# Two-score exponentials, two roots on GpSimd and a bias in the residual, in a fused two-layer transformer

**Trace summary.** The page is one execution under the profiler, slowest core; times in us unless marked ns, Lnnn a source line. Parts: engine busy times, 40 slices in busy tenths (PEclk is TensorE's granted clock), DMA queues, the critical chain, the costliest instruction groups (busy, mean ns, idle before and its releaser), DMA issues.

```text
span 898.2 us, 17965 instructions
## 1 busy us (share of the span) xinstructions
PE 747.3 (83%) x6360; PEld 432.8 (48%) x6360; DVE 643.6 (72%) x1537; ACT 516.8 (58%) x1096; POOL 378.9 (42%) x612
## 2 busy tenths in 40 slices
PE   1966899889898988888889967787988988878996
PEld 1744645445554545335556743433434443345664
DVE  8875686767768686563776587789888788856443
ACT  2466565747476565454455654676777666554554
POOL 7413144546364641234454552223442433163654
PEclk9968979998999988589999996999889797798999
DMA  9004433223030321000000472325524540000111
GB/s 262 8 1 83 72 109 72 64 61 78 1 77 13 67 59 19 2 1 1 1 1 1 78 110 88 76 39 84 76 52 55 91 75 3 1 1 16 31 31 46
DMA packets 64857, 45.12 MB, mean 50 GB/s; under 512 B 9600, under 2 KB 63456, under 8 KB 64768
## 3 DMA queue, kind: packets, MB, share of 16 engines
q1 hardware_dynamic: 64768, 43.97, 24.7%
HBM read 30.34 MB, written 13.43 MB: 49 GB/s over the span
## 4 chain that ended last, share of the span: by engine, by line
PE 34%; issue 19%; DVE 19%; POOL 8%; ACT 6%; DMA 4%; SPq 3%; POOLq 0%; DVEq 0%; ACTq 0%
PE bank L932 5%; PE bank L1440 4%; POOL r L1742 4%; DVE pr L1112 4%; PE bank L915 4%; PE bank L885 4%; SPq L1195 3%; PE bank L953 3%; PE bank L831 3%; DVE rden L1123 2%; PE bank L249 2%; DMA ks<-bounce 2%; PE bank L865 2%; PE bank L1455 2%; DVE nd L1120 2%
## 5 line engine op out<-in xcount | busy, mean ns | idle before, releaser
L915 PE MATMUL bank<-qs,ks 114*128 114x328 f16 (+1 forms) x512 | 156.6, 336 | 23.9 <-DVE pr L1112 10.9
L932 PE MATMUL bank<-pr,vp 82*32 82x164 f32 x2048 | 138.5, 347 | 12.4 <-ACT pr L1011 11.9
L1008 ACT ACTIVATE pr<-bank 82x328 f32<-82x328 f32 x256 | 107.0, 437 | 70.6 <-PE bank L915 68.0
L1086 DVE TENSOR_REDUCE mx<-bank 82x3 f32<-82x492 f32 (+1 forms) x192 | 112.2, 600 | 49.1 <-PE bank L865 48.1
L1112 DVE TENSOR_SCALAR pr<-bank 82x328 f32<-82x328 f32 x256 | 113.2, 482 | 24.1 <-PE bank L915 23.9
L1167 POOL TENSOR_TENSOR ol<-on,oh 128x164 f16<-128x164 f32 x64 | 32.1, 501 | 220.4 <-ACT oh L1045 220.4
L1011 ACT ACTIVATE pr<-pr 82x1312 f32<-82x1312 f32 x64 | 82.9, 1295 | 37.0 <-DVE pr L1112 36.8
L915 PEld LDWEIGHTS bank<-qs,ks 114*128 114x128 f16 (+1 forms) x512 | 48.4, 102 | 80.1 <-DVE pr L1112 25.7
L865 PE MATMUL bank<-ks,qs 112*128 112x164 f16 x512 | 74.1, 253 | 13.6 <-DVE mx L1086 9.2
L932 PEld LDWEIGHTS bank<-pr,vp 82*32 82x32 f32 x2048 | 42.8, 114 | 87.3 <-issue 55.9
L1123 DVE RECIPROCAL rden<-nd 128x164 f32<-128x164 f32 x64 | 75.4, 1178 | 2.2
(11 more groups left out here) (228 smaller groups left out, 1617.7 us busy)
## 6 DMA issues: line engine op xcount, KB each, us to landing
qs<-bounce SPq DMA_DIRECT2D x112, 82.0 KB, 3.2
ks<-bounce SPq DMA_DIRECT2D x112, 82.0 KB, 3.9
bounce<-qkh SPq DMA_DIRECT2D x32, 164.0 KB, 2.4
bounce<-qkl SPq DMA_DIRECT2D x32, 164.0 KB, 2.8
out<-r SPq DMA_DIRECT2D x8, 320.0 KB
r<-in_txt SPq DMA_DIRECT2D x4, 512.0 KB, 9.9
r<-in_L_ffn_w SPq DMA_DIRECT2D x2, 1024.0 KB, 7.9
xs<-in_x SPq DMA_DIRECT2D x3, 576.0 KB, 7.4
```

The lines of the kernel that those rows point to most:

```text
L915: pe.matmul(self.score_bank(i, g)[:, 0:T].rearrange("p (h q) -> p h q", h=2), ks_flat[par][0:self.KX, k0:k0 + P], qs_pair[par][0:self.KX, ...
L932: m = pe.matmul(self.avb[c][32 * jj:32 * jj + 32, hh * S:(hh + 1) * S], vp[par][:, bb, kt, c * JJ + jj, hh, :], pr[:, t % PR, jj, hh * S:( ...
L1008: act.activation(pr[:, t % PR, jj, :], self.score_bank(i, g)[0:SH, 0:T], ACT.Exp, scale=DH ** -0.5).then_inc(s["ex"], 1)
L1086: v.tensor_reduce(mx[:, bb, qt, 8 * hh + p0:8 * hh + p0 + n], self.maxb[u % 2][0:SH, 0:n * S].rearrange("p (h k) -> p h k", h=n), AX.X, AL ...
```

**Old kernel.**

| | before |
|---|---|
| median of three runs | 901.87 us (901.24 to 905.17) |
| the profiled execution's own time | 899.96 us |
| its span in the profile | 898.2 us |
| TensorE matmul busy | 747.3 us (83%) |
| VectorE busy | 643.6 us (72%) |
| ScalarE busy | 516.8 us (58%) |
| GpSimd busy | 378.9 us (42%) |

**Task.**

```python
h = h + gated(_layernorm(h))                 # L0_ffn
# _L1_attn_ref(x = _layernorm(h)):
xn = _layernorm(x, ln_gamma, ln_beta)
Q, K, V = (heads of xn @ Wq.T, xn @ Wk.T, xn @ Wv.T)   # 16 heads of 16
scores = einsum('bhqd,bhkd->bhqk', Q, K) * (Hd ** -0.5 * 0.5)
scores = clip(scores, -10.0, 10.0)
attn = softmax(scores)
out = einsum('bhqk,bhkd->bhqd', attn, V) @ Wo.T + bo
return x + 0.1 * out
# then
h = h + _L1_attn_ref(_layernorm(h))          # x inside is the normalised h
h = h + plain(_layernorm(h))                 # L1_ffn, follows the residual
```

**Modification.** In the second attention ScalarE takes the exponential after every second score, of two scores; the weighing waits for both parts. The scaled bias `bo01` is added to the residual by ScalarE ahead of time (tiles 0 to 4 during the gated layer, 5 to 7 during tiles 1 to 3 of the attention), and VectorE adds 0.1 times the projection's bank to it, in place of the copy by ScalarE and the addition of that copy. The three Newton steps and the widening for the gated layer's last two tiles go to GpSimd, with `ve`, `rstd` and `t` in SBUF in place of a bank, so that the bank is free once `ve` is read; the steps of tile 0 at which the norms' parts stand are moved. The queries' and keys' steps of tile 0 are spread over 18 to 24.

```diff
@@ -231,6 +231,23 @@
                 root_guess(v, self.w["ve"][:, w], self.w["rstd"][:, w], self.s["ln_root"])
+
+            def pool_steps(self, p, n, half):
+
+                s, both = self.s, lambda buf: buf[:, :].rearrange("p (f j) -> p f j", f=2)
+                x, r, t = both(self.w["ve"]), both(self.w["rstd"]), both(self.w["t"])
+                for k in range(3):
+                    done = self.NR * n + 1 + 3 * k
+                    p.wait_ge(s["ln_root"], done)
+                    p.tensor_tensor(t, x, r, ALU.mult).then_inc(s["ln_root"], 1)
+                    p.wait_ge(s["ln_root"], done + 1)
+                    p.tensor_tensor(t, t, r, ALU.mult).then_inc(s["ln_root"], 1)
+                    p.wait_ge(s["ln_root"], done + 2)
+                    p.tensor_tensor(t, t, three_halves[:, :].unsqueeze(1).to_broadcast([P, 2, SH]), ALU.add).then_inc(half, 1)
+                    p.wait_ge(half, 3 * (n + 2 - NT) + k + 1)
+                    p.tensor_tensor(r, r, t, ALU.mult).then_inc(s["ln_root"], 1)
+                for f in range(2):
+                    self.wide(p, n, f)
...
@@ -919,7 +935,7 @@
                 if hh == 0:
-                    pe.wait_ge(s["ex"], NS * i + 4 * t + 4 if self.first else 8 * i + t + 1)
+                    pe.wait_ge(s["ex"], NS * i + 4 * t + 4 if self.first else 16 * i + 2 * t + 2)
                     if t % 4 == 0:
@@ -946,7 +962,7 @@
                 pe.wait_ge(s["olo"], 4 * l + 4)
-                claim(pe, 1 - k, s["h" if self.first else "up"], 2 * l + k + 1)
+                claim(pe, 1 - k, s["h"], 2 * l + k + 1)
                 n = 0
@@ -1006,9 +1022,9 @@
                     act.activation(pr[:, t % PR, jj, :], self.score_bank(i, g)[0:SH, 0:T], ACT.Exp, scale=DH ** -0.5).then_inc(s["ex"], 1)
-                elif jj == 3:
+                elif jj % 2:
                     act.wait_ge(s["cl"], NS * i + g + 1)
-                    act.activation(pr[:, t % PR, :, :], pr[:, t % PR, :, :], ACT.Exp).then_inc(s["ex"], 1)
+                    act.activation(pr[:, t % PR, jj - 1:jj + 1, :], pr[:, t % PR, jj - 1:jj + 1, :], ACT.Exp).then_inc(s["ex"], 1)
@@ -1029,12 +1045,13 @@
-            def update1(self, act, l, k):
-                s = self.s
-                act.wait_ge(s["pj"], 2 * l + k + 1)
-                if l:
-                    act.wait_ge(s["h"], 2 * l)
-                act.activation(upd[:, k, :], bank[1 - k][:, 0:T], ACT.Identity, scale=0.1, bias=bo01[:, k:k + 1]).then_inc(s["up"], 1)
+            def bias(self, act, l):
+
+                act.wait_ge(self.before.s["ln_res"], l + 1)
+                if l == 0:
+                    act.wait_ge(self.s["bo"], 1)
+                for k in range(KD):
+                    act.activation(hT[:, k, tile_cols(l)], hT[:, k, tile_cols(l)], ACT.Identity, bias=bo01[:, k:k + 1]).then_inc(self.s["bias"], 1)
@@ -1140,8 +1157,10 @@
                 else:
-                    v.wait_ge(s["up"], 2 * l + k + 1)
-                    v.tensor_tensor(hT[:, k, tile_cols(l)], hT[:, k, tile_cols(l)], upd[:, k, :], ALU.add).then_inc(s["h"], 1)
+                    v.wait_ge(s["bias"], 2 * l + 2)
+                    v.wait_ge(s["pj"], 2 * l + k + 1)
+                    v.scalar_tensor_tensor(out=hT[:, k, tile_cols(l)], in0=bank[1 - k][:, 0:T], scalar=0.1, in1=hT[:, k, tile_cols(l)],
+                                           op0=ALU.mult, op1=ALU.add).then_inc(s["h"], 1)
@@ -1211,7 +1230,7 @@
                 if i == 0:
-                    return dict(QK=(20, 20, 20, 20), HIGH=(24, 25, 26, 27), VAL=26)
+                    return dict(QK=(18, 20, 22, 24), HIGH=(20, 22, 24, 26), VAL=26)
                 return dict(QK=(1, 10, 18, 25), HIGH=(4, 13, 21, 28), VAL=6)
@@ -1268,8 +1287,8 @@
                     self.ln.act_hi(act, i - 2)
-                if not self.first and i and g in (12, 13):
-                    self.update1(act, l, g - 12)
+                if not self.first and i in (1, 2, 3) and g == 13:
+                    self.bias(act, i + 4)
                 if has_a and g in w["HIGH"]:
@@ -1384,9 +1403,10 @@
                 self.att = att
-                self.s = semaphores("w_in", "cast", "turn", "wt", "up", "act", "hid", "hh", "hl", "dn", "h")
+                self.s = semaphores("w_in", "cast", "turn", "wt", "up", "act", "hid", "hh", "hl", "dn", "h", "half")
                 work = lnw | {"ve": bank[0][:, SH:3 * SH], "last": bank[0][:, SH:3 * SH], "t": bank[0][:, 3 * SH:5 * SH]}
                 self.ln = Norm(bank[0], True, twice=True, work=work, back=bank[1], before=att.ln, xc=[lnw["xc"], xc2])
+                self.tail = Norm(bank[0], True, twice=True, s=self.ln.s, back=bank[1], before=att.ln, xc=[lnw["xc"], xc2])
@@ -1462,7 +1482,10 @@
             def norm_var(self, pe, l):
-                claim(pe, 0, self.ln.s["ln_root"], self.ln.NR * (l + 1))
+                if l < NT - 2:
+                    claim(pe, 0, self.ln.s["ln_root"], self.ln.NR * (l + 1))
+                else:
+                    claim(pe, 0, self.ln.s["ln_ve"], l + 1)
                 self.ln.pe_var(pe, l)
@@ -1536,6 +1559,10 @@
                 self.ln.steps(v, l, range(0, 1))
+
+            def root_tail(self, v, l):
+                self.tail.dve_ve(v, l)
+                self.tail.dve_guess(v, l)
@@ -1834,17 +1861,17 @@
                                 ffn0.norm_var(pe, LAST - 1)
-                            if g == 5:
+                            if g == 7:
                                 ffn0.norm_mean(pe, LAST)
-                            if g == 8:
+                            if g == 12:
                                 ffn0.norm_back(pe, LAST - 1)
-                            if g == 10:
+                            if g == 13:
+                                ffn0.norm_var(pe, LAST)
+                            if g == 14:
                                 ffn0.norm_back2(pe, LAST - 1)
-                            if g == 11:
-                                ffn0.norm_var(pe, LAST)
-                            if g == 16:
+                            if g == 25:
                                 ffn0.norm_back(pe, LAST)
-                            if g == 18:
+                            if g == 30:
                                 ffn0.norm_back2(pe, LAST)
@@ -1917,6 +1944,8 @@
                             att0.ln.act_square(act, LAST)
+                        if i >= 3 and m == 3:
+                            att1.bias(act, i - 3)
                         if (i, m) == (2, 1):
@@ -1930,9 +1959,6 @@
                 for i in range(NT):
-                    if i == 1:
-                        act.wait_ge(ffn0.ln.s["ln_res"], NT)
-                        act.wait_ge(att1.s["bo"], 1)
                     for g in range(NS):
@@ -1940,11 +1966,11 @@
                                 ffn0.affine_hi(act, LAST - 2)
-                            if g == 6:
+                            if g == 8:
                                 ffn0.ln.act_square(act, LAST)
-                            if g == 11:
+                            if g == 15:
                                 ffn0.affine_hi(act, LAST - 1)
-                            if g == 19:
+                            if g == 31:
                                 ffn0.affine_hi(act, LAST)
@@ -1961,8 +1987,6 @@
                             att1.high_out(act, LAST, 3)
-                        if i == 0 and m in (6, 7):
-                            att1.update1(act, LAST, m - 6)
                         if (i, m) == (1, 2):
@@ -2032,26 +2056,18 @@
                             if g == 1:
-                                ffn0.root_first(v, LAST - 1)
-                            if g == 2:
-                                ffn0.ln.steps(v, LAST - 1, range(1, 2))
-                            if g == 3:
-                                ffn0.root_last(v, LAST - 1)
-                            if g == 5:
+                                ffn0.root_tail(v, LAST - 1)
+                            if g == 7:
                                 ffn0.ln.dve_center(v, LAST)
-                            if g == 8:
+                            if g == 12:
                                 ffn0.ln.dve_scale(v, LAST - 1)
-                            if g == 10:
+                            if g == 14:
                                 ffn0.ln.dve_scale2(v, LAST - 1)
-                            if g == 11:
-                                ffn0.root_first(v, LAST)
-                            if g == 12:
-                                ffn0.ln.steps(v, LAST, range(1, 2))
-                            if g == 13:
-                                ffn0.root_last(v, LAST)
-                            if g == 16:
+                            if g == 15:
+                                ffn0.root_tail(v, LAST)
+                            if g == 25:
                                 ffn0.ln.dve_scale(v, LAST)
-                            if g == 18:
+                            if g == 30:
```

(16 more changed lines are left out.)

**Effect.** Slower: a run takes 1.6% more time than it did.

| | before | after |
|---|---|---|
| median | 901.96 us (901.24 to 905.17, 4 runs) | 917.38 us (915.19 to 917.93, 4 runs) |
| ratio to before | | 1.0159, 95% interval 1.013 to 1.0189 |
| span in the profile | 898.2 us | 916.0 us |

The account below looks back on a forecast made before the run. Hand-overs between engines running in program order were taken to bound the second attention. Exponentials and residual 10 us, plus first tile 5, minus gated-layer bias 1, gave 14 us, so 888 us, range 879 to 899 us.

Parts of the forecast that it names:

- the worst case: Whole kernel, the strongest case for a slowdown: first tile loses 5 us, each later tile 0.5 us, ending at 910 us.
- the one on the exponentials: Second attention: exponentials of two let the last end 0.55 us earlier, giving TensorE 3 to 4 us, about 0.6 a tile.
- The residual: Second attention: VectorE reads the bank itself, bias already added; TensorE's wait of 0.9 us a tile should vanish.
- The roots on GpSimd: Second attention's first tile: GpSimd takes two roots, about 9 us each, sparing TensorE's waits for VectorE; 5 us back.
- The bias in the gated layer: Gated layer, where TensorE is busier: adding the bias there may cost 1 us.
- The way to the other side: Second attention: GpSimd's roots come late, extra ScalarE instructions delay copies that free banks; 910 us; slower given 0.08.

**Why the prediction was wrong.**

The forecast was 888 us, a gain of 14 us; the kernel took 917.38 us against 901.96 us. That is also beyond the 910 us of the worst case that the forecast named.

**The main cause.** The first exponential of each pair stands at the second of a group's four steps in ScalarE's list, and waits there for a clip by VectorE. Work that needs no such clip stands behind it: the far halves, copies by ScalarE that VectorE's softmax division waits for, and the copies that free TensorE's banks. VectorE, kept waiting for the far halves, clips later, and the next exponential waits longer. With both exponentials moved to the fourth step, where the one of four had stood, the kernel took 882.38 us: the same instructions, 35 us less by the medians (30 by the ratios to the kernel before). Going back to four at a time gave 888.14 us, and the pairs put alone into the kernel before gave 934.52 us, 33 us slower than that kernel. So placed, the pairs cost 29 us in the changed kernel. Putting the far halves ahead of the waiting exponential gave back about 19 us (894.36 us), and putting the second step's other work ahead of it about 10 us (904.67 us).

**The step that failed** is the one on the exponentials: that the second of them "ends 0.55 us earlier after the last clip" and gives TensorE 3 to 4 us back over six tiles. It looked at the second exponential only. It never asked what stands behind the first, and when that one's input is there. The duration was right (744 ns, with 750 forecast from a square of the same size), the added ScalarE time was right (11.9 us over eight tiles, with 1.6 a tile forecast) and harmless, since the kernel with both at the fourth step has it too; and TensorE's wait for the exponential, 6.8 us in 180 us before, was 6.8 us after. In the kernel with both exponentials at the fourth step it was 9.6 us over the whole stage against 11.4 us before, so even there this wait shrank by 2 us only.

**The idle time was misread.** That ScalarE "has 8.7 us idle" in a tile was taken as room. It was room, but the tile needed ScalarE free at set moments: its idle time in front of exponentials rose from 36.8 to 105.7 us over the stage, while its busy time stayed near 163 us. Most of this rise is idle time that stood in front of other ScalarE work before (ahead of the squares it fell from 19.5 to 1.5 us); all its idle time together rose from 93.9 to 108.4 us. Idle spent at the head of an ordered list blocks what is behind it.

The Trainium skill, Perfetto Trace Analysis, section "Per-instruction lifecycle: what the profiler-reported window actually captures", says that a wait on a semaphore falls outside the reported duration. This trace agrees: exponentials that waited 2 and 3 us show the same 0.75 us as those that did not. So ScalarE's busy column does not show this cost, and the idle column before the group does.

**The clock shows in nearly half of it.** Over the second attention the changed kernel ran at a mean granted clock of 0.84 of full speed, the one with exponentials of four at 0.88, the one with pairs at the fourth step at 0.90, and the one with pairs alone at 0.79. Here are the stage of the changed kernel, of the one with exponentials of four and of the one with the far halves put ahead (from:to, length; busy us and count of TensorE's matmuls and weight loads, VectorE, ScalarE, GpSimd; clock; DMA share; GB/s):

```profile
534.40:805.60 271.20, 218.37 (x1889) 105.10 (x1893) 207.96 (x485) 162.78 (x339) 99.19 (x175) 0.84 0.34 58
```

```profile
533.30:777.60 244.30, 206.11 (x1885) 100.80 (x1889) 206.73 (x485) 159.50 (x277) 99.60 (x176) 0.88 0.37 64
```

```profile
530.70:780.90 250.20, 202.94 (x1889) 100.26 (x1893) 207.22 (x484) 163.07 (x341) 98.95 (x175) 0.91 0.36 63
```

For nearly the same count of matmuls the first two had TensorE busy 218.4 and 206.1 us: 12 of the 27 us between their stages are slower matmuls, the other 15 us idle time. The Trainium skill, TensorE: Matmul & The Clock Gate, section "Part 1: The HAM clock gate", says the default is the throttled state and activity releases it. The order of the four kernels named first agrees roughly: TensorE idles 38 us of the stage at 0.88 and at 0.90, 53 at 0.84 and 57 at 0.79. The kernel with the far halves ahead does not fit this order: it idles 47 us and ran at 0.91. So the idle time of a stage alone does not fix its clock. That the waits cause the clock, and not both one thing, wasn't tried by itself.

**The residual** came out at the forecast size, but not shown by the forecast way. A bias added ahead and an update read straight from the bank were to make a wait of about 0.9 us a tile vanish, some 6 us; alone they gave 6.7 us by the medians (ratio 0.9943, 0.9907 to 0.9978, which allows 2 to 8 us). TensorE's wait fell from 5.3 to 3.2 us in six tiles, 0.35 us a tile, and didn't vanish. In the profiled executions TensorE's idle time over the stage hardly moved (48.6 and 48.4 us), and the stage's 5.6 us are matmuls at a higher granted clock, 0.90 in place of 0.87. Whether the residual brings that clock stays open, so the size was met in part by luck.

**The roots on GpSimd** were to give 5 us and gave about 7, together with the moved steps: tile 0 takes 41.0 us with them and 47.9 us without. GpSimd took 9 us for a root, as estimated, though the step of 0.36 us on 82 columns in that estimate is not the one that runs: twelve steps on 164 columns took 0.50 to 0.54 us each and started 0.6 us apart. In the changed kernel TensorE met one of them 2 us too early, which cost little. **The bias in the gated layer** was to cost 1 us: from that layer's first matmul on a normalised tile to its last it is 131.8 us before, 130.8 us in the kernel with the bias and exponentials of four, and 134.6 us in the changed kernel, which has the same code there. A cost of 1 us can't be told from this scatter.

**The way to the other side** that the forecast named was half right. GpSimd's roots did not hold up tile 0, which gained. That "the extra ScalarE instructions delay the copies that free banks" is the second of the two paths found, but it was priced at 0.5 us a tile, and by the extra work; the measured loss of the later tiles is 3.2 us each (22.6 us over seven; 4.2 us each against the same kernel with exponentials of four), and comes from the order. The other path, the far halves, was not named. A slower kernel was given a chance of 0.08.

**What to carry to other kernels.**

Before splitting an operation so that a part can start earlier, list what stands behind the new part in its engine's order, and when its input arrives: a part placed where its input isn't ready yet delays the work behind it by the wait as well as by its duration. Put it where its input is sure to be there, or behind the work that others wait for. The sign in the profile is an idle column that grows in front of a cheap group (here 36.8 to 105.7 us) while the busy time of that engine stays. Compare the engine's whole idle time too, since part of the growth can be idle time that only moved.

**What the runs showed of the hardware.**

An exponential of 82x656 elements took 745 ns and one of 82x1312 took 1295 ns: 0.84 ns for each column more and about 0.19 us fixed (estimates from the two durations). The Trainium skill, ScalarE: Activation LUTs, section "Rules for kernel authors", gives about 0.83 ns per element, and about 0.3 us for an instruction whose bias is a pointer operand. The slope agrees; the program gives these exponentials no bias, so the second figure is not tested here. Two exponentials issued back to back took 1.38 us in the timeline, less than 0.1 us beyond the one of four. Over the whole stage ScalarE was busy 8.0 us longer with 64 pairs at the fourth step than with 64 exponentials of four (167.5 and 159.5 us), 0.13 us a pair.

The stage is more sensitive to order than expected: moving the first exponential of each pair from a group's second step to its fourth changed the kernel by 35 us, 3.8%, by the medians.
